# Placing the first expert layer's turned rows and adding their bias in one VectorE operation

**Profiler page.** The page is one execution under the profiler, slowest core; times in us unless marked ns, Lnnn a source line. Parts: engine busy times, 40 slices in busy tenths (PEclk is TensorE's granted clock), DMA queues, the critical chain, the costliest instruction groups (busy, mean ns, idle before and its releaser), DMA issues. The chain is left out here.

```text
span 3812.2 us, 153909 instructions
## 1 busy us (share of the span) xinstructions
PE 3651.2 (96%) x52814; PEld 2810.3 (74%) x52814; DVE 3370.2 (88%) x11799; ACT 3382.3 (89%) x7056; POOL 3058.3 (80%) x3753
## 2 busy tenths in 40 slices
PE   8999999999999999999999999999999999999671
PEld 5777777777777777777777777777777777777441
DVE  7888889988999889998899889998999988998771
ACT  7999999999999999999999999999999999999420
POOL 6888888888898888888888888888888888888516
PEclk9999999999999999999999999999999999999785
DMA  4555555555555555555555555555555555556561
GB/s 133 154 154 149 153 153 155 152 152 153 154 154 152 153 152 157 154 151 152 155 152 154 154 153 154 150 155 154 152 152 156 153 151 152 156 154 181 165 236 45
DMA packets 371966, 583.79 MB, mean 153 GB/s; under 512 B 89052, under 2 KB 90652, under 8 KB 371740
## 3 DMA queue, kind: packets, MB, share of 16 engines
q1 hardware_dynamic: 365648, 571.84, 52.8%
q0 software_dynamic: 4096, 8.32, 0.8%
q10 hardware_dynamic: 1996, 1.52, 0.1%
HBM read 173.05 MB, written 139.33 MB: 82 GB/s over the span
## 5 line engine op out<-in xcount | busy, mean ns | idle before, releaser
L567 POOL TENSOR_SCALAR tn<-arena_a,rstd,nmr 128x128 f32<-128x128 f32 x2048 | 890.9, 448 | 349.7 <-DVE nmr L885 342.1
L755 ACT ACTIVATE arena_b<-arena_d,nmr,rstd 128x128 f32<-128x128 f32 x2048 | 846.2, 491 | 78.3 <-DVE nmr L885 70.2
L591 POOL TENSOR_TENSOR rstd<-vareps,minus_half 128x8 f32<-128x8 f32 (+1 forms) x521 | 848.5, 1629 | 13.0 <-DVE vareps L916 13.0
L579 POOL TENSOR_TENSOR arena_a<-arena_d,bp_sb 128x512 f32<-128x512 f32 x512 | 654.0, 1277 | 66.3 <-POOL tn L567 6.5
L598 POOL TENSOR_TENSOR arena_c<-arena_c,rc 128x512 f32<-128x512 f32 x512 | 536.9, 1049 | 168.7 <-DVE rc L970 168.7
L862 DVE TENSOR_TENSOR arena_a<-bank,arena_a 128x512 f32<-128x512 f32 x512 | 350.0, 684 | 280.6 <-PE bank L703 278.9
L669 PE MATMUL bank<-arena_b,w_sb 128*128 128x512 f32 x1024 | 578.2, 647 | 1.1 <-ACT arena_b L774 1.1
L662 PE MATMUL bank<-arena_b,arena_c 128*32 128x128 f32 x16384 | 543.5, 273 | 9.4 <-DMA arena_b<-arena_c 9.2
L703 PE MATMUL bank<-wp_sb,oT 128*128 128x128 f32 x4096 | 542.3, 276 | 1.9 <-ACT oT L764 1.6
L648 PE MATMUL bank<-arena_a,arena_b 128*32 128x128 f32 x16384 | 541.8, 273 | 2.2 <-ACT bank L778 2.2
L696 PE MATMUL bank<-w_sb,arena_b 128*128 128x128 f32 x4096 | 541.3, 275 | 0.0
(11 more groups left out here) (138 smaller groups left out, 6765.8 us busy)
## 6 DMA issues: line engine op xcount, KB each, us to landing
arena_d<-in_x SPq DMA_DIRECT2D x512, 256.0 KB, 3.0
arena_a<-arena_b SPq DMA_DIRECT2D x2048, 64.0 KB
arena_b<-arena_c SPq DMA_DIRECT2D x2048, 64.0 KB, 2.0
out<-arena_a SPq DMA_DIRECT2D x512, 256.0 KB, 3.1
arena_a<-in_L_ffn_weight SPq DMA_DIRECT2D x40, 256.0 KB, 7.0
arena_b<-in_L_ffn_weight SPq DMA_DIRECT2D x40, 256.0 KB, 6.5
w1h<-in_L_ffn_weight SPq DMA_DIRECT2D x24, 256.0 KB, 4.6
w2h<-in_L_ffn_weight SPq DMA_DIRECT2D x24, 256.0 KB, 4.3
```

The source lines that it names most:

```text
L567: ins = pool.tensor_scalar(tn[k][:, C * j:C * j + C], t[:, C * j:C * j + C], rstd[i][:, 4 + j:5 + j], nmr[i][:, 4 + j:5 + j], ALU.mult, AL ...
L579: pool.tensor_tensor(b, xin[(u - XT) % 4].rearrange("p (j c) -> p j c", j=J), bp_sb[:, :].unsqueeze(1).to_broadcast([P, J, C]), ALU.add)\
L591: pool.tensor_tensor(rstd[i][:, lo:hi], vareps[i][:, lo:hi], minus_half[:, lo:hi], ALU.pow)\
L755: ins = nc.scalar.activation(xn[i][:, C * j:C * j + C], xin[(u - XN) % 4][:, C * j:C * j + C], ACT.Identity, bias=nmr[i][:, j:j + 1], scal ...
```

**Timings so far.**

- time, median of 3 runs: 3814.16 us (3813.52 to 3815.18)
- the profiled execution: its own time, its span: 3814.09 us, 3812.2 us
- busy over the whole span: PE 96%, VectorE (DVE) 88%, ScalarE (ACT) 89%, GpSimd (POOL) 80%
- mean granted TensorE clock: 0.979
- ScalarE, two placings of one group: 0.66 us
- GpSimd, one addition of the bias, mean of 8: 1.272 us
- ScalarE, one Gelu, mean of 8: 0.630 us
- TensorE, one count; token rows of one pair, at the quicker pace: 1.10 us; 1.15 us
- VectorE's wait for the first count: 10.99 us, up to 3642.83 us

**Reference program.**

```python
t = t + _L0_ffn_ref(_ln_t(t), gate_w, gate_b, weight1, weight2)

# in _L0_ffn_ref: B, S, D, E, H, O, K = (16 images here, 16384 tokens, 128, 64, 512, 128, 8)
vals, idx = jax.lax.top_k(probs.transpose(0, 2, 1), K)
...
pooled = jnp.einsum('bked,bke->bed', gathered, topv)
ones = jnp.ones((E, Bn, 1), dtype=x.dtype)
h = jnp.concatenate([pooled.transpose(1, 0, 2), ones], axis=-1)
h = jax.nn.gelu(jnp.einsum('ebd,edh->ebh', h, weight1), approximate=False)
h = jnp.concatenate([h, ones], axis=-1)
out = jnp.einsum('ebh,eho->ebo', h, weight2)
out = out.transpose(1, 0, 2)
weighted = jnp.einsum('beo,bke->bkeo', out, topv).reshape(Bn, K * E, O)
outputs = jnp.zeros((Bn, Sn, O), dtype=x.dtype)
outputs = outputs.at[jnp.arange(Bn)[:, None], flat_idx].add(weighted)
```

**Change tried.** The 16 operations of ScalarE that place a group's turned rows, and the 8 of GpSimd that add the bias, become 16 additions of VectorE, which read the turned rows from PSUM and the bias, and write `hid`. They stand at fixed places of VectorE's program: group 0 ahead of the second half of pair 1's `select`, group 1 behind `places(0)`, group 2 in the middle of pair 2, none in pair 3, groups 3 to 6 in the middle of pairs 4 to 7, group 7 behind `places(6)`. Gelu waits for both halves of its group; a semaphore goes.

```diff
@@ gpsimd
                 rstd_of_pair(pool, PAIRS - 1)
-                for g in range(NE):
-
-                    pool.wait_ge(h_placed, 2 * g + 2)
-                    hv = hid[g % 2][:, :].rearrange("p (e a b) -> p e a b", e=8, a=J)
-                    pool.tensor_tensor(hv, hv, b1T[:, :, 8 * g:8 * g + 8].rearrange("p a e -> p e a").unsqueeze(3)
-                                       .to_broadcast([P, 8, J, B]), ALU.add).then_inc(h_biased, 1)
@@ vector
+                def place_hidden(g):
+
+                    for h in range(2):
+                        dve.wait_ge(h_turned, 2 * g + h + 1)
+                        if g >= 2:
+                            dve.wait_ge(o_done, g - 1)
+                        e = 8 * g + 4 * h
+                        dve.tensor_tensor(
+                            hid[g % 2][:, 256 * h:256 * h + 256].rearrange("p (q a b) -> p q a b", q=4, a=J),
+                            ps_r[h][:, :].rearrange("p (a q d b) -> p q a d b", a=J, q=4, d=2)[:, :, :, 0, :],
+                            b1T[:, :, e:e + 4].rearrange("p a e -> p e a").unsqueeze(3).to_broadcast([P, 4, J, B]),
+                            ALU.add).then_inc(h_placed, 1)
...
                 for part in range(4):
                     pool_rows(dve, b, part)
+                place_hidden(0)
                 select(1, 1)
                 places(0)
+                place_hidden(1)
                 for b in range(2, PAIRS):
                     select(b, 0)
+                    if b >= 4:
+                        place_hidden(b - 1)
+                    else:
+                        place_hidden(2) if b == 2 else None
                     select(b, 1)
                     places(b - 1)
+                place_hidden(NE - 1)
                 places(PAIRS - 1)
@@ scalar
                 for g in range(NE):
-                    for h in range(2):
-                        act.wait_ge(h_turned, 2 * g + h + 1)
-                        if g >= 2:
-                            act.wait_ge(o_done, g - 1)
-                        nc.scalar.activation(
-                            hid[g % 2][:, 256 * h:256 * h + 256].rearrange("p (q a b) -> p q a b", q=4, a=J),
-                            ps_r[h][:, :].rearrange("p (a q d b) -> p q a d b", a=J, q=4, d=2)[:, :, :, 0, :],
-                            ACT.Copy).then_inc(h_placed, 1)
-                    act.wait_ge(h_biased, g + 1)
+                    act.wait_ge(h_placed, 2 * g + 2)
                     nc.scalar.activation(hid[g % 2][:, :], hid[g % 2][:, :], ACT.Gelu).then_inc(h_ready, 1)
```

More of the change, by code:

```diff
@@ L1026, in metaformer_layer @@
         h_done = sem("h_done")
-        h_biased = sem("h_biased")
         h_ready = sem("h_ready")
```

**Forecast.** VectorE bounds the phase before; afterwards a loop through Gelu, experts and count does. Three loops (47 to 49 us) and a last (11 us) put group 7 at 3733 us, 28 us late, the rest unchanged: 3841 us, 3829 to 3848.

**Outcome.** New time over old: 1.0059, so slower.

| | before | after |
|---|---|---|
| time, median of 3 runs | 3814.16 us | 3837.29 us (3834.93 to 3837.73) |
| the profiled execution: its own time, its span | 3814.09 us, 3812.2 us | 3834.93 us, 3833.2 us |
| ratio, 95% interval | | 1.0059 (1.0041 to 1.0077) |

The change makes the kernel 23.1 us slower, 0.6%. The span of the profiled execution grows by 21.0 us.

The account below looks back on a forecast made before the run.

Parts of the forecast that it names:

- 28 us: Last phase: group 7's experts start at 3733 us, 28 us late, and what follows is unchanged.
- VectorE set the pace of this phase: Last phase before the change: VectorE never waits from first count to sixth pair's products, about 11.6 us a pair.
- the moved work itself is cheap: Sixteen placings on VectorE: 0.38 us for each 256-element addition, 0.75 us for a group.
- groups 0 to 2 gain 1 to 3 us: Last phase: ScalarE's and GpSimd's shares, 0.66 and 1.28 us a group, leave the way to Gelu; these groups gain 1 to 3 us.
- pair 3's masked product stays where it was: VectorE, pair 3: masked product stays near 3666.59 us, so group 3's experts start at about 3673.5 us.
- its rival: Loop's waits hide behind selecting, VectorE's stalls beside GpSimd's additions go: 3812 us; no separate chance is given.
- The length of the loop: From group 3 on, placing to next masked product: 15 us, 1.2 us more with token rows; last, without selecting, 11 us.
- the slower pace of TensorE belongs to the price: After TensorE's waits of over 5 us, experts take 5.0 us and turning about 1.7 us in each loop.
- the two sums of the prediction, 28 and 18 us: Group 7's lateness: 28 us as forecast, 18 us at TensorE's quicker pace.

**Why the prediction was right in its mechanism, and 28 us was too much.**

**The main cause.** The change is 23.1 us slower because VectorE, an in-order engine that had hardly a pause in this phase (busy for 30.95 of 32.60 us ahead of the last experts in the kernel before), now places group 3 and the later groups one pair too late in its program. Groups 3 to 6 close a loop: placing, Gelu, the group's experts on TensorE, turning, the count, and only then the next masked product of VectorE. Group 7 stands behind the whole of pair 7. With the same additions, each in its own pair, the kernel took 3817.29 us; with only group 7 late, 3824.10 us. So the loop is worth 13.2 us and the last group 6.8 us. The remaining 3.1 us go when groups 4 to 7 stand ahead of the first half of their own pair: 3812.76 us, no different from before. The Trainium skill, "PSUM — Partial Sum Buffer", section "Engine vs sequencer instructions", says that the queues of ScalarE, VectorE and GpSimd are strict first in, first out. The trace agrees: group 3 was turned by 3657.6 us, but its additions started at 3670.81 us, behind all that stands ahead of them in VectorE's program, and ScalarE's Gelu waited 17.0 us in one piece for them.

**That VectorE set the pace of this phase: right for the kernel before.** There a pair took it 11.8 us (five pairs in 59.10 us), a little more than the 11.6 us stated in the forecast. After the change the loop sets the pace from group 3 on, as forecast, and VectorE is busy for 38.59 of the 54.70 us from 3672 us to the last experts. An account from pair 1's masked product to the experts of group 7 shows where the time went. It was 61.76 us before (3642.83 to 3704.59) and is 84.25 us after (3642.42 to 3726.67). Of the 22.5 us more, 13.5 us are VectorE's four waits for the count in pairs 4 to 7. Another 11.3 us are one pair more ahead of the last experts: they followed pair 6's masked product before, and pair 7's now. The two make 24.8 us, 2.3 us too much, and these are gained: VectorE's other work became quicker by more than the additions cost.

**That the moved work itself is cheap: right.** 0.38 us was forecast for an addition, and it took 0.418 us; but as two additions overlap their neighbours a little, a pair with a group's two took 11.36 us where a pair without took 10.82 us, 0.54 us more and not the 0.75 us forecast. The strongest proof is the opposite kernel: the order of the change with all of the work left on ScalarE and GpSimd took 3848.24 us, slower than the change. The order makes the loss; with this order, moving the work takes some of it back.

**That groups 0 to 2 gain 1 to 3 us: right.** Their experts start at 3636.26, 3644.98 and 3653.67 us, where they started at 3636.66, 3645.19 and 3655.97 us, although this execution entered the phase 1.0 us later (its first turning of this phase on TensorE at 3627.79 in place of 3626.79 us). On the same clock they start 1.4, 1.2 and 3.3 us earlier.

**That pair 3's masked product stays where it was: wrong.** The forecast kept it near 3666.59 us and group 3's experts at 3673.5 us. It let VectorE's stalls beside GpSimd's additions go only in its rival, where the loop's waits would hide behind selecting and the time be 3812 us. But they go in any case once GpSimd no longer adds. In the kernel before, the timelines of GpSimd and of VectorE show two of them:

```profile
3662.99 1.25 POOL L1077 TENSOR_TENSOR oT<-oT,b1T 128x512 f32<-128x512 f32 x1 [7.73 <-ACT oT L1214]
3674.01 1.09 POOL L1077 TENSOR_TENSOR oT<-oT,b1T 128x512 f32<-128x512 f32 x1 [9.77 <-ACT oT L1214]
```

```profile
3663.32 1.20 DVE L1106 TENSOR_SCALAR early<-logits,tokf,top_p 128x512 f32<-128x512 f32 x1
3664.56 0.69 DVE L1110 TENSOR_TENSOR arena_c<-arena_c,early 128x512 f32<-128x512 f32 x1
...
3674.07 1.58 DVE L1110 TENSOR_TENSOR arena_c<-arena_c,early 128x512 f32<-128x512 f32 x1
```

Seven of GpSimd's eight additions fell into VectorE's work, and beside each of the seven one operation of VectorE was stretched: four products took 1.20 to 1.22 us in place of 0.55, one sum 1.58 and one masked product 1.46 us in place of 0.69, and one operation of the places 0.86 us in place of 0.17, 5.0 us in all. After the change none of the 56 products is above 0.55 us and none of the 56 sums above 0.70 us. So pair 3's masked product came at 3665.34 us, 2.2 us earlier on the clock of the execution before; and group 3's experts followed at 3672.28 us. The stalls are not all of it: from pair 1's masked product to pair 3's it took 22.92 us in place of 23.76 us, with four additions more, which is 0.8 us. The other 1.4 us is the earlier start of group 0, which pair 1's masked product gains too, because it waits for the count behind that group's experts. The Trainium skill, "SBUF — State Buffer", section "Who interferes with whom", says that VectorE shares one of its two pairs of SBUF ports with GpSimd, that this pair is an exclusive lock, and that a VectorE instruction with two inputs in SBUF contends with a GpSimd instruction that reads SBUF. The trace agrees for the sum: it started 0.06 us behind GpSimd's addition and took 0.89 us longer.

**The length of the loop: right in kind, too long by a tenth.** 16.2 us with token rows and 15 us without were forecast; from one group's experts to the next it took 15.16, 15.92, 13.91 and, without selecting, 9.40 us, where 11 us was forecast. The four together are 54.4 us against 59.5 us. The largest term that was mis-sized is TensorE's part: 5.0 us of experts and 1.7 us of turning were taken at the slower pace throughout, 6.7 us for a group. From the start of the experts to the end of the turning it was 5.9, 6.7, 5.8 and 5.6 us for groups 3 to 6, because the pace came back during the experts of three of them. That is 2.8 of the 5.1 us; the rest is rounding up and small terms, as the way from the masked product to the additions, 5.5 us in place of 5.7. With the start 1.2 us too late the forecast put group 7 at 3733 us, 6.3 us behind the measured 3726.67 us; that its experts started at the quicker pace made what follows 1.1 us shorter, where no difference was forecast.

**That the slower pace of TensorE belongs to the price: right, but smaller than forecast.** 10 us lay between the two sums of the prediction, 28 and 18 us. Useless transposes in TensorE's waits took 4 to 7 us off the change (3830.55 us; 6.7 us by the medians, 4.4 us by the profiled executions), and VectorE's waits for the count fell from 13.5 to 9.3 us; the quicker pace was not held everywhere. The windows of the phase from 3672 us to the last experts (length; busy times of TensorE's matmuls, its weight loads, VectorE, ScalarE and GpSimd; granted clock, DMA share, GB/s), before, after, and after with the transposes, show the mean granted clock as 0.87, 0.77 and 0.90 of the full 2.4 GHz:

```profile
3672.00:3704.60 32.60, 25.47 (x437) 16.55 (x430) 30.95 (x54) 9.38 (x20) 5.10 (x4) 0.87 0.77 261
```

```profile
3672.00:3726.70 54.70, 36.16 (x596) 24.29 (x596) 38.59 (x77) 9.02 (x17) 0.00 (x0) 0.77 0.45 147
```

```profile
3672.00:3723.40 51.40, 44.04 (x697) 33.20 (x697) 39.48 (x79) 9.44 (x17) 0.00 (x0) 0.90 0.48 165
```

What stays open: how much would be left at the quicker pace throughout, since no run held it in every loop.

**What to carry to other kernels.**

When work moves to an engine that runs in order and is the bound, ask first where in its program it stands and who waits for its result; here the place was worth 20 to 25 us, and moving the work nothing that could be seen. Look for a loop: if the engine later waits for something that stands behind the moved operation on another engine, every round adds the whole way round, and a place one round earlier opens it. Count also what the move takes away elsewhere: GpSimd's additions had stretched VectorE's operations, and their going paid for the new ones.

**What the runs showed of the hardware that was not expected.**

TensorE's pace after a short wait was not the same each time: after 1.77 us of idle time behind a stretch of transposes, the experts' first 32 products took 1.93 us in one group, 1.07 us in the next and 1.35 us in the one after. After 2.67 us, ahead of group 7 of the change, they took 1.07 us, and the second 32 of the same group 1.93 us. The two paces are the two levels of the clock: over the first 1.36 us of that group the granted clock was 1.00 (2.4 GHz), over the next 2.42 us 0.52 (1.2 GHz). A group's experts took 2.8 us at the quicker pace throughout and 5.0 us at the slower, so a forecast that takes the wrong one for a whole group is off by 2.2 us.
